# A three-layer CIN on embeddings with a tower: sums over d merged in the first pairs, a tower group shared between two passes

### What does this kernel compute?

```python
e = jnp.stack([tbl_0[ids[:, 0]], ..., tbl_31[ids[:, 31]]], axis=1)   # 1024 x 32 x 16
x0 = xk = e
for W in (W0, W1, W2):                       # 32 x h x 64, h = 32, 64, 64
    xk = relu(jnp.einsum('bmd,bhd,mhk->bkd', x0, xk, W))
    outs.append(jnp.sum(xk, axis=2))         # the sum over d
z = jnp.concatenate(outs, axis=1)
h = jnp.concatenate([z, dense_ctx], axis=1)  # 1024 x 208
h = jnp.maximum(h @ W_top1 + b_top1, 0.0)    # 512
h = jnp.maximum(h @ W_top2 + b_top2, 0.0)    # 256
return h @ W_top3
```

### What was edited?

The sums over d of the first pairs are no longer twelve reductions of one layer, spread between the products. One of a single layer stays in pair 0; the others become one merged reduction behind the last product of pair 0 (two layers) and of pairs 1 and 2 (three layers), and one in layer 1 of pair 4. One semaphore, `reduced`, counts them, and `reduced_late` those near the end. The tower's hidden1 stays in the pass of layer 2 of an even n, hidden2 and scores go into that of the next odd n; ScalarE's rectifications and its copy of the score go with them. The features of a group wait for the hidden1 of the group before (`h1_done`), where they waited for its score. Own squares are weighed at step 1 of layer 1, where it was step 2. The diff, cut to its core:

```diff
@@ -179,10 +179,7 @@
 
         def wait_reduced(engine, n, p):
 
-            if isinstance(p, int) and p < (4, 4, 3)[n]:
-                engine.wait_ge(reduced[n], p + 1)
-            else:
-                engine.wait_ge(reduced_all, p - (3, 2, 1)[n])
+            engine.wait_ge(reduced, p + n + 1)
 
         def filled(par, half):
 
@@ -304,9 +301,10 @@
             def load_features(g):
                 wait_reduced(sp, 2, 2 * g + 1)
                 sp.nop(nofuse=True)
-
-                sp.wait_ge(mlp_free, g + 1)
-                sp.nop(nofuse=True)
+                if not (isinstance(g, int) and g == 0):
+
+                    sp.wait_ge(h1_done, g)
+                    sp.nop(nofuse=True)
                 for n in range(2):
                     for c in range(2):
                         sp.dma_start(feat[UNITS * n:UNITS * n + UNITS, 0, :].rearrange(
@@ -539,7 +537,10 @@
                 relu0(i, n + 1)
                 relu1(i, n)
                 if n % 2 == 0:
-                    tower(2 * i + (n - 4) // 2)
+                    rectify_h1(2 * i + (n - 4) // 2)
+                else:
+                    rectify_h2(2 * i + (n - 5) // 2)
+                    keep_score(2 * i + (n - 5) // 2)
                 relu2(p - 1)
 
             with act.Fori(0, ROUNDS) as i:
@@ -548,12 +549,14 @@
             for n in range(4, 7):
                 both_layers(ROUNDS, n)
             last = PAIRS - 1
+            rectify_h2(OLAST - 2)
+            keep_score(OLAST - 2)
             relu1(ROUNDS, 7)
             tower(OLAST - 1)
             relu2(last - 1)
 
             act.wait_ge(prod_used, first2(last) + TS)
-            act.wait_ge(reduced[2], HALVED + 1)
+            act.wait_ge(reduced_late, 2)
             for a in range(2):
                 some = slice(HALF // 2 * a, HALF // 2 * a + HALF // 2)
                 nc.scalar.activation(y[2][:, some], acc[2][:, some], ACT.Relu).then_inc(relued_last, 1)
@@ -588,7 +591,7 @@
                 nc.vector.tensor_tensor(prod[u][:].rearrange("p t (s g x) -> p t s g x", s=2, g=2), tiles, rows_u,
                                         ALU.mult).then_inc(prod_ready, 1)
 
-            def half_layer1(p, c, between):
+            def half_layer1(p, c):
                 dve.wait_ge(spread_done, p + 2 if p else c + 1)
                 for u in range(TS // 2):
                     if p < 2 or c == 0:
@@ -598,10 +601,10 @@
                             else:
                                 dve.wait_ge(xrep_in[p % 2][t], 16 * (p // 2 + 1))
                     half_products(first1(p) + TS // 2 * c, u, c, xrep[p % 2], rows(p, c))
-                    for m, of in between.get(u, ()):
-                        reduce_d(m, of)
-
-            def half_layer2(p, c, between):
+                    if p == 0 and c == 1 and u == 1:
+                        reduce_d(0, 0, reduced)
+
+            def half_layer2(p, c):
                 if p == c == 0:
                     dve.wait_ge(spread2_done, 1)
                     rows2 = first_rows2
@@ -610,21 +613,20 @@
                     rows2 = yrep2[p % 2][:, :, HALF * c:HALF * c + HALF].rearrange("p s (g x) -> p s g x", g=2)
                 for u in range(TS // 2):
                     half_products(first2(p) + TS // 2 * c, u, c, xrep[p % 2], rows2)
-                    for m, of in between.get(u, ()):
-                        reduce_d(m, of)
-
-            def reduce_d(n, p):
+
+            def reduce_d(n, p, made):
                 dve.wait_ge(relued[n], p + 1)
                 nc.vector.tensor_reduce(zt[:, p + n, n, :], y[n][:].rearrange("p (r d) -> p r d", d=DIM), AXX,
-                                        ALU.add).then_inc(reduced[n] if (n, p) != (0, HALVED + 1) else reduced_all, 1)
+                                        ALU.add).then_inc(made, 1)
 
             def reduce_all(p):
 
-                for n in range(3):
+                layers = 2 if isinstance(p, int) and p == 0 else 3
+                for n in range(layers):
                     dve.wait_ge(relued[n], p + 2 - n)
-                nc.vector.tensor_reduce(zt[:, bass.ds(p + 1, 1), :, :].rearrange("u o n r -> u (o n r)"),
-                                        y_all[:].rearrange("p n (r d) -> p (n r) d", d=DIM), AXX,
-                                        ALU.add).then_inc(reduced_all, 1)
+                nc.vector.tensor_reduce(zt[:, bass.ds(p + 1, 1), 0:layers, :].rearrange("u o n r -> u (o n r)"),
+                                        y_all[:, 0:layers, :].rearrange("p n (r d) -> p (n r) d", d=DIM), AXX,
+                                        ALU.add).then_inc(reduced, 1)
 
             def layer1(i, n, between):
                 p, _, _, par, half = pair(i, n)
@@ -632,19 +634,16 @@
                 for t in range(TS):
                     dve.wait_ge(xrep_in[par][t], 16 * (half + 1))
                     products(first1(p) + t, t, xrep[par], yrep1[par])
-                    for of in between.get(t, ()):
-                        if isinstance(of, tuple):
-                            reduce_d(*of)
-                        else:
-                            reduce_all(of)
+                    if t in between:
+                        reduce_all(between[t])
 
             def layer2(i, n, between):
                 p, _, _, par, half = pair(i, n)
                 dve.wait_ge(yrep2_in[par], REPLICATED * filled(par, half))
                 for t in range(TS):
                     products(first2(p) + t, t, xrep[par], yrep2[par])
-                    for m, of in between.get(t, ()):
-                        reduce_d(m, of)
+                    if t in between:
+                        reduce_d(*between[t], reduced_late)
 
 
             dve.wait_ge(ids_first, 16)
@@ -668,18 +667,18 @@
                                                own_acc[FIELDS * q:FIELDS * q + FIELDS, :], ALU.subtract)
                 made.then_inc(mlp_free if q == QUADS - 1 else w0_step, 1)
             for p in range(HALVED):
-                half_layer1(p, 0, {1: ((0, p),)} if p else {})
-                half_layer1(p, 1, {0: ((2, 0),)} if p == 1 else {} if p else {1: ((0, 0),)})
-                half_layer2(p, 0, {2: ((1, p),)} if 0 < p < HALVED - 1 else {})
-                half_layer2(p, 1, {} if p else {0: ((1, p),)})
-            reduce_d(2, 1)
-            layer1(0, 3, {1: ((1, 2),), 3: ((0, 3),), 5: ((2, 2),)})
-            layer1(0, 4, {1: ((1, 3),), 5: ((0, 4),)})
+                for c in range(2):
+                    half_layer1(p, c)
+                for c in range(2):
+                    half_layer2(p, c)
+                reduce_all(p)
+            layer1(0, 3, {})
+            layer1(0, 4, {5: 3})
 
             def both_layers(i, n):
                 p = pair(i, n)[0]
                 layer2(i, n - 1, {})
-                layer1(i, n + 1, {4: (p,)})
+                layer1(i, n + 1, {4: p})
 
             with dve.Fori(0, ROUNDS) as i:
                 for n in range(4, 4 + SLOTS):
@@ -687,12 +686,12 @@
             for n in range(4, 7):
                 both_layers(ROUNDS, n)
             last = PAIRS - 1
-            layer2(ROUNDS, 6, {6: ((1, last),)})
+            layer2(ROUNDS, 6, {6: (1, last)})
             dve.wait_ge(yrep2_in[1], REPLICATED * filled(1, last // 2))
             for t in range(TS - 1):
                 products(first2(last) + t, t, xrep[1], yrep2[1])
                 if t == 2:
-                    reduce_d(2, last - 1)
+                    reduce_d(2, last - 1, reduced_late)
 
             dve.wait_ge(prod_used, 16 * PAIRS - RING)
             for s in range(SS):
@@ -898,16 +897,17 @@
                     contract(first1(p), t, w1_sb, acc[1])
                     next_layer0(i, n + 1, t, sums_at, layer0_at)
 
-            def layer2(p, group=None):
+            def layer2(p, lower=None, upper=None):
+
                 pe.wait_ge(relued[2], p)
                 for t in range(TS):
                     contract(first2(p), t, w2_sb, acc[2])
-                    if t == 1 and group is not None:
-                        hidden1(group)
-                    if t == 4 and group is not None:
-                        hidden2(group)
-                    if t == 6 and group is not None:
-                        scores(group)
+                    if t == 1 and lower is not None:
+                        hidden1(lower)
+                    if t == 4 and upper is not None:
+                        hidden2(upper)
+                    if t == 6 and upper is not None:
+                        scores(upper)
 
             def last_dense():
 
@@ -922,7 +922,7 @@
                     nc.tensor.matmul(h1_last[m], wt1_sb[:, 0, P * m:P * m + P], feat[:, 0, :], start=False, stop=False)
 
             def mlp_last():
-                pe.wait_ge(reduced[2], HALVED + 1)
+                pe.wait_ge(reduced_late, 2)
                 pe.wait_ge(reduced_last, 2)
                 for c in range(2):
                     w_z2 = wt1_z2[UNITS:P, :] if c else wt1_sb[0:UNITS, 1, :]
```

(23 more changed lines are left out.)

### What does the profiler show before the change?

How to read it: one execution, slowest core, us unless ns; L and a number is a source line. 1 busy time by engine, 2 the same in 40 slices (tenths; PEclk the granted TensorE clock), 3 DMA queues, 4 the chain that set the end, 5 groups by cost and what they waited for, 6 DMA issues and landing times.

```text
span 632.8 us, 9649 instructions
## 1 busy us (share of the span) xinstructions
PE 613.3 (97%) x3793; PEld 262.4 (41%) x3796; DVE 595.5 (94%) x295; ACT 114.2 (18%) x193; POOL 422.1 (67%) x262
## 2 busy tenths in 40 slices
PE   6899999999999999999999999999999999998998
PEld 3555656553333333343334333343333433342443
DVE  1589999989999999999999999999999999999995
ACT  1303020311301203121211303012031211110101
POOL 5778787888888888888888888888888700000000
PEclk9999999999999999999999999999999999999999
DMA  6557346658747184753919266380936538091200
GB/s 196 152 145 239 101 116 250 196 105 288 218 136 280 32 258 136 228 188 100 315 15 346 63 204 216 101 311 7 321 99 209 205 85 323 8 349 55 68 13 0
DMA packets 60563, 105.66 MB, mean 167 GB/s; under 512 B 16241, under 2 KB 27873, under 8 KB 60530
## 3 DMA queue, kind: packets, MB, share of 16 engines
q1 hardware_dynamic: 34914, 73.21, 33.2%
q10 hardware_dynamic: 17424, 29.87, 16.1%
q0 software_dynamic: 8192, 2.11, 3.6%
HBM read 72.42 MB, written 2.10 MB: 118 GB/s over the span
## 4 chain that ended last, share of the span: by engine, by line
PE 55%; DVE 17%; issue 16%; DMA 5%; ACTq 3%; ACT 2%; POOL 1%; DVEq 0%; SPq 0%
PE banks L858 29%; DVE prod L576 13%; PE banks L831 10%; PE banks L746 6%; PE banks L727 4%; ACTq L217 3%; DVE prod L588 3%; DMA xrep<-x_scratch 2%; PE banks L877 2%; DMA yrep<-y_all 2%; PE banks L757 2%; POOL emb L242 1%; PE banks L869 1%; DVE zt L625 1%; PE banks L795 1%
## 5 line engine op out<-in xcount | busy, mean ns | idle before, releaser
L242 POOL DMA_INDIRECT emb<-in_table,rows_sb x256 | 421.6, 1647 | 77.9 <-issue 77.6
L576 DVE TENSOR_TENSOR prod<-xrep,yrep 128x2048 f32<-128x2048 f32 x207 | 457.9, 2281 | 3.3 <-PE banks L858 1.7
L858 PE MATMUL banks<-prod,w_sb 128*64 128x512 f32 x1664 | 376.2, 595 | 4.1 <-DVE prod L576 2.5
L858 PEld LDWEIGHTS banks<-prod,w_sb 128*64 128x64 f32 x1664 | 115.6, 137 | 227.1 <-issue 203.7
L831 PE MATMUL banks<-prod,w_sb 128*64 128x256 f32 x768 | 87.6, 382 | 3.2 <-DVE prod L588 2.1
L588 DVE TENSOR_TENSOR prod<-xrep,banks 128x2048 f32<-128x2048 f32 x28 | 62.3, 2281 | 12.7 <-DMA xrep<-x_scratch 11.5
L402 ACT ACTIVATE squares<-banks 128x1024 f32<-128x1024 f32 x60 | 58.2, 1023 | 72.2 <-PE banks L727 72.2
L831 PEld LDWEIGHTS banks<-prod,w_sb 128*64 128x64 f32 x768 | 53.7, 137 | 36.2 <-issue 7.4
L746 PE MATMUL banks<-squares,w_sb 128*64 128x512 f32 (+1 forms) x272 | 63.7, 569 | 0.2 <-ACT squares L412 0.2
L588 DVE TENSOR_TENSOR prod<-xrep,yrep 128x2048 f32<-128x2048 f32 x20 | 44.8, 2287 | 1.8 <-PE banks L831 1.8
L727 PE MATMUL banks<-emb,pick_sb 32*128 32x256 f32 (+1 forms) x544 | 36.7, 387 | 1.8 <-DMA emb<-in_table,rows_sb 0.8
(11 more groups left out here) (52 smaller groups left out, 106.3 us busy)
## 6 DMA issues: line engine op xcount, KB each, us to landing
xrep<-x_scratch SPq DMA_DIRECT2D x112, 512.0 KB, 6.7
yrep<-y_all ACTq DMA_DIRECT2D x102, 256.0 KB, 7.1
xrep<-x_scratch SPq DMA_DIRECT2D x32, 256.0 KB, 5.2
emb<-in_table,rows_sb POOLq DMA_INDIRECT x256
yrep<-y_all SPq DMA_DIRECT2D x14, 128.0 KB
x_scratch<-emb SPq DMA_DIRECT2D x52, 32.0 KB
w_sb<-in_w ACTq DMA_DIRECT2D x2, 512.0 KB, 6.8
yrep<-y_all ACTq DMA_DIRECT2D x6, 128.0 KB
```

What stands on the lines that cost most here:

```text
L242: nc.gpsimd.indirect_dma_start(emb[slot][:, j * DIM:j * DIM + DIM], None, table, bass.IndirectOffsetOnAxis(ap=rows_sb[:, JS * p + j:JS * p ...
L576: nc.vector.tensor_tensor(prod[t % RING][:], xr[:, t:t + 1, :].to_broadcast([P, SS, COLS]), yr[:], ALU.mult).then_inc(prod_ready, 1)
L858: mm = nc.tensor.matmul(to[UNITS * c:UNITS * c + UNITS, :], w[:, t, s, :], prod[t % RING][:, s, HALF * c:HALF * c + HALF], start=(t == 0 a ...
```

### What were the times without the change?

| what | us |
|---|---|
| median of 3 runs (633.39 to 635.25) | 634.08 |
| time of the profiled execution | 634.61 |
| its span | 632.8 |
| TensorE busy (97% of the span) | 613.3 |
| VectorE busy (94%) | 595.5 |
| ScalarE busy (18%) | 114.2 |
| GpSimd busy (67%) | 422.1 |

### What was predicted before the run?

VectorE was taken to set the time from the end of pair 2, with TensorE nearly as full. The terms 0.3 + 1.35 + 1.3 gave about 2.9 us off 634.08 us, so 631.2 us, range 628.8 to 633.9 us.

### Did it help?

Change in run time: -0.48%.

The changed kernel takes 631.57 us (median of 8 runs, 630.52 to 634.35) beside 634.22 us before (8 runs, 633.39 to 635.84). The ratio is 0.9952 with a 95% interval of 0.9931 to 0.9973: 3.0 us faster, between 1.7 and 4.4 us.

The account below looks back on a forecast made before the run.

Parts of the forecast that it names:

- the sums behind pair 2: VectorE behind pair 2: five single reductions (3.0 us) give way to one merged (1.66 us), 1.35 us less.
- The tower's gain: First pass holding a whole tower group: VectorE's 1.11 us wait and most of 0.6 us elsewhere vanish, 1.3 us together.
- The statement that VectorE was without gaps in the rest of the loop: Rest of the loop: VectorE already has no gaps, so sharing the tower group out brings nothing there.
- The premise: From the end of pair 2 VectorE sets the time, its 11 products of 24.30 us following at 2.21 us.
- Pairs 0 to 2: Waits for TensorE (2.2 us) and for spread rows (0.8 us) mostly swallow what VectorE saves; 0.3 us counted.
- The way to a slower end: Merged reductions wait for the next pair's late layer 0, about 1 us at three boundaries: about 637 us; slower end 0.06.
- Merging as such: VectorE's path: twelve single reductions, 7.2 us, become about 6.7 us, a gain of only 0.5 us by itself.
- Own squares sooner: Layer 1: the earlier weighing of own squares lies off the path, 0 us.
- The earlier loading of features: Tower groups: the earlier features lie off the path, 0 us.

### Why was the prediction right, and where its parts were off?

The forecast was 631.2 us, a gain of 2.9 us; measured were 631.57 us and a ratio of 0.9952, 3.0 us (1.7 to 4.4). The total held. The split of it did not, and that the sum came out so near is in part luck: 1.35 us too much for the sums behind pair 2 was made up by too little for the tower and for pair 1.

**The main cause.** The gain comes mostly from the tower. In the kernel before TensorE did all three layers of the first group, and a wait of 0.66 us for ScalarE, inside one pass of layer 2, and reached the next pair's sums at 205.00 us; with hidden2 and the scores moved to the next pass it reached them at 201.46 us. With the tower's part alone the kernel took 632.15 us, 2.2 us less than before (1.1 to 3.2), and its trace is 2.81 us shorter behind hidden1 (the tower's first layer) of the first group and unchanged ahead of it. How that divides between the work moved and the wait that went with it was not tried.

**The tower's gain was put at 1.3 us: right in mechanism, too small in size.** The step counted VectorE's wait of 1.11 us for TensorE at 198.2 us and, in words, most of another 0.6 us; but its 1.3 us holds only 0.2 us of that, and both waits of 0.28 us, in the next pair, went away. It also overlooked that TensorE's lateness also shows as gaps too small for such a list, and as later ones: VectorE lost 1.24 us between hidden1 and the loop's first reduction, 0.86 us in the next pair and 0.71 us in two later ones. The distance from one reduction to the next showed it, 37.75 and once 37.50 us where an undisturbed pair takes 36.89 us. The statement that VectorE was without gaps in the rest of the loop was therefore wrong too: one of its larger waits, 0.52 us at 382.55 us, lay there, ended by a load. The 0.71 us late in the loop is absent from all three traces that have the tower shared out, and the trace with the reductions' part alone lost 0.77 us there; but it is absent also from the one with the first sums cut short and the tower left as it was, so it isn't shown to hang on the tower; the 2.1 us before it are.

**The step that failed: five single reductions behind pair 2 replaced by one merged, 1.35 us less.** The premise was that VectorE sets the time from the end of pair 2 on. In the kernel before it does so only from about 205 us. With the reductions' part alone VectorE needed 68.10 us from the start of pair 3 to the loop's first reduction, exactly as before: the time came back as a wait of 1.25 us for TensorE's contractions. VectorE had looked full there because the small sums filled what would have been its waits. Busy time doesn't tell, with TensorE at 20.00 and VectorE at 19.94 of 20 us between 140 and 160 us; that less work for VectorE brought nothing shows that TensorE set the pace. The same stretch takes 66.87 us with the tower's part alone and 66.86 us with both parts (own squares weighed at step 2), so the merging brings nothing there in either case.

**Pairs 0 to 2: put at 0.3 us; the trace shows more.** The forecast held that waits for TensorE would swallow most of what VectorE saves there. With the reductions' part alone the kernel took 633.56 us, 1.3 us less than before (0.2 to 2.3). Its trace shows 0.87 us gained between the spreads of pairs 1 and 2 (TensorE's first work on the rows of each), where three sums used to stand between products that held TensorE up, and 0.66 us left at hidden1. So by the traces the reductions as a whole brought 0.7 us of the 1.65 us that they were given, and that in pair 1. Whether they are worth more than the 0.7 us of the trace the times can't tell.

**The way to a slower end did not open.** It was that merged sums wait for the next pair's layer 0 and hold VectorE at the pair boundaries. In the changed kernel none of the merged sums has idle time ahead of it.

**Merging as such saves little, as said.** Three sums of one layer take 1.80 us of the path and a merged one 1.66 us, about 0.07 us for each instruction saved. The Trainium skill, Perfetto Trace Analysis, section Optimizing Scalar/DVE Operations, gives about 60 ns of per-instruction overhead for VectorE on SBUF; the 0.07 us of this trace is close to it.

**Own squares sooner: 0, as said.** With their weighing put back to step 2 the changed kernel took 631.58 us, against 631.57 us with it. The earlier loading of features was not tried alone; TensorE's waits list none for features in either kernel.

**How much VectorE's time was worth there.** With the first twelve sums cut to 16 columns and the rest of them left out, 6.2 us less work for VectorE, the kernel took 632.24 us, 1.7 us less (0.6 to 2.8). Between the spread of pair 1's rows and hidden1, where ten of these sums lie, 5.2 us less work for VectorE brought TensorE there 1.55 us sooner: 1.03 us for the three sums in pair 1 and 0.52 us for the seven behind it. In the changed kernel the border lies earlier. There a wait of 1.41 us for a load at 158.9 us, in one profiled execution, left TensorE's start of hidden1 where it was, but made what follows 1.49 us longer than in the trace of its near twin (own squares weighed one step later) without that wait: with TensorE relieved of hidden2 and the scores, VectorE sets the time already from about 159 us.

### What carries over to other kernels?

An engine that shows no gaps need not be the one that sets the time: small work that can be moved may be filling its waits. Compare the starts of milestones on the other engine, and see whether they move. The Trainium skill (Perfetto Trace Analysis, section Optimization Strategy) speaks of kernels with regimes between which the most-contended engine changes; that is so here: in the kernel before TensorE led up to about 205 us and VectorE behind it, and the largest gain was in moving part of TensorE's work from ahead of that border to behind it. The border moves with the change, so a price found for an engine's time before it need not hold after it. To measure how far the other engine lags, take the distance between repeated landmarks of the saturated engine (36.89 us against 37.75 us), not the listed waits, which leave out many small ones.

### What did the runs show that was not expected?

One profiled execution can differ by about half of the effect. The changed kernel's own profile was of its slowest run and held a wait of 1.41 us for a load that its near twin (own squares weighed one step later) did not have, and the spread of pair 1's rows began between 59.65 and 61.12 us in six traces. Equal start times in two traces can therefore mislead: hidden1 of the first group stood at 187.31 and 187.28 us before and after, though the changed kernel had gained 0.65 us by then. Intervals between landmarks repeat far better: from that spread to hidden1 it took 126.97 us in both traces with the single sums whole (before, and with the tower's part alone), and 126.31 to 126.32 us in the three with the merged sums.
